# Layer 3 of a four-layer model: the first pair's loads, lower parts and the second pair's casts placed elsewhere

## The edit

The loads of pair 0 for layer 3 (places, x2, the adapter's matrices, gamma and beta) are issued by SyncE at the end of the experts' block, once the last expert's weights have been used. Places, x2, gamma and beta lie in the buffers of the experts' weights (`w1e`, `w2e`), which live on until the end of layer 3; the others have buffers on the right side of the memory. The lower parts of pair 0's results move from GpSimd to VectorE, ahead of VectorE's setup, which moves behind them. In the first step the upper parts of pair 1 are cast by ScalarE after pair 0's input has been kept, instead of before its adapter, and pair 1's one-hot matrices are made on VectorE at the step's end, instead of ahead of pair 0's norm. TensorE waits for the setup at pair 0's second adapter product instead of at its start. Other pairs keep their order.

```diff
--- before.py
+++ after.py
@@ -58,6 +58,9 @@
             layers_0_and_1(nc, t, scratch, keep)
             keep["y_all"] = hold.sb("y_all", [P, NP, Q, (E // 2) * D])
 
+            keep["right"] = make_holder(nc, whole, side="right")
+            keep["w1e"] = hold.sb("w1e", [P, KD * HID])
+            keep["w2e"] = hold.sb("w2e", [P, HC * D])
             keep["l3"] = dict(
                 conv=hold.sb("conv", [P, HC, 4]),
                 taps=hold.sb("taps", [P, 2, HC, 3, P], F32R),
@@ -980,8 +983,8 @@
     with ExitStack() as ctx:
         h = make_holder(nc, ctx)
         w = dict(
-            w1e=h.sb("w1e", [P, KD * HID]),
-            w2e=h.sb("w2e", [P, HC * D]),
+            w1e=keep["w1e"],
+            w2e=keep["w2e"],
             w2hi=h.sb("w2hi", [P, HC, D], F32R),
             w2lo=h.sb("w2lo", [P, HC, D], F32R),
 
@@ -1003,7 +1006,25 @@
         )
         choose_and_gather(nc, t, scratch, keep, w)
         passed_on.close()
-        experts(nc, t, keep, w)
+        right = keep["right"]
+        keep["l3"].update(
+            slot=right.sb("slot", [P, 1]),
+            idx=right.sb("idx3", [1, B], I32),
+            x2=keep["w2e"][:, 0:TILES * D],
+            places=keep["w1e"][:, :].rearrange("p (q n) -> p q n", q=Q),
+            aw1=right.sb("aw1", [P, Q, KD * A3]),
+            aw2=right.sb("aw2", [A3 + 1, Q, D]),
+            ab1=right.sb("ab1", [A3, Q]),
+            gamma=keep["w2e"][:, TILES * D:(TILES + Q) * D].rearrange("p (q d) -> p q d", q=Q),
+            beta=keep["w2e"][:, (TILES + Q) * D:(TILES + 2 * Q) * D].rearrange("p (q d) -> p q d", q=Q),
+            idx_in=right.sem("idx3_in"),
+            const_in=right.sem("const3_in"),
+            x2_in=right.sem("x2_in"),
+            pl_in=right.sem("pl_in"),
+            a_in=right.sem("a_in"),
+            ln_in=right.sem("ln_in"),
+        )
+        experts(nc, t, scratch, keep, w)
 
 
 def choose_and_gather(nc, t, scratch, keep, w):
@@ -1224,7 +1245,7 @@
                         nc.tensor.matmul(bank[6 + half][:], shift[:], bw[0:LR, half * 512:(half + 1) * 512], start=True, stop=True).then_inc(up_done, 1)
 
 
-def experts(nc, t, keep, w):
+def experts(nc, t, scratch, keep, w):
     with ExitStack() as ctx:
         h = make_holder(nc, ctx)
         sb, sem = h.sb, h.sem
@@ -1279,11 +1300,17 @@
         def _(sp):
             sp.dma_start(conv[:], t["L3_conv"]).then_inc(conv_in, 16)
             sp.dma_start(raw, t["L3_ffn_w1"].rearrange("p (a n) -> p a n", a=2 * Q)).then_inc(raw_in, 16)
+            sp.dma_start(l3["slot"][:], t["slot"]).then_inc(l3["const_in"], 16)
+            sp.dma_start(l3["idx"][:], t["itok_B_0_8"].rearrange("(o n) -> o n", o=1)).then_inc(l3["idx_in"], 16)
             with sp.Fori(1, E) as expert:
                 sp.wait_ge(bw_done, 2 * expert)
                 sp.dma_start(w1e[:], t["L2_ffn_w1"][bass.ds(expert, 1), :, :].rearrange("o p n -> p (o n)")).then_inc(w1_in, 16)
                 sp.wait_ge(w2lo_ready, HC * expert)
                 sp.dma_start(w2e[:], t["L2_ffn_w2"][bass.ds(expert, 1), :, :].rearrange("o p n -> p (o n)")).then_inc(w2_in, 16)
+            sp.wait_ge(l3["idx_in"], 16)
+            sp.wait_ge(bw_done, 2 * E)
+            sp.wait_ge(w2lo_ready, HC * E)
+            load_pair_of_layer_3(sp, t, scratch, l3, 0)
 
         @block.gpsimd
         def _(pool):
@@ -1509,6 +1536,31 @@
             weigh_last(E // 2 - 1, 2 * PARTS - 1)
 
 
+def load_pair_of_layer_3(sp, t, scratch, l3, f, put_ready=None, x3_ready=None, ad_done=None, gb_ready=None):
+    first = is_first(f)
+    if not first:
+        sp.wait_ge(put_ready, Q * f)
+    for q in range(Q):
+        for half in range(Q):
+            par = q ^ half
+            sp.dma_start(l3["places"][half * CAP:(half + 1) * CAP, q, :].rearrange("p (e n) -> p e n", e=E // 2),
+                         scratch["places"][bass.ds(f, 1), q, par:E:2, :].to_broadcast([CAP, E // 2, S])).then_inc(l3["pl_in"], 16)
+    if not first:
+        sp.wait_ge(x3_ready, Q * f)
+    sp.dma_start(l3["x2"][:], scratch["x2"][bass.ds(f, 1), :, :].rearrange("o p n -> p (o n)")).then_inc(l3["x2_in"], 16)
+    for q in range(Q):
+        lang = sp.value_load(l3["idx"][0:1, bass.ds(f + NP * q, 1)], min_val=0, max_val=9)
+        if q == 0 and not first:
+            sp.wait_ge(ad_done, Q * f)
+        sp.dma_start(l3["aw1"][:, q, :], t["L3_cond_W1"][bass.ds(lang, 1), :, :].rearrange("o p n -> p (o n)")).then_inc(l3["a_in"], 16)
+        sp.dma_start(l3["aw2"][:, q, :], t["L3_cond_W2"][bass.ds(lang, 1), :, :].rearrange("o p n -> p (o n)")).then_inc(l3["a_in"], 16)
+        sp.dma_start(l3["ab1"][:, q:q + 1], t["L3_cond_b1"][bass.ds(lang, 1), :, :].rearrange("o p n -> p (o n)")).then_inc(l3["a_in"], 16)
+        if q == 0 and not first:
+            sp.wait_ge(gb_ready, f)
+        sp.dma_start(l3["gamma"][:, q, :], t["L3_cond_gamma"][bass.ds(lang, 1), :].to_broadcast([P, D])).then_inc(l3["ln_in"], 16)
+        sp.dma_start(l3["beta"][:, q, :], t["L3_cond_beta"][bass.ds(lang, 1), :].to_broadcast([P, D])).then_inc(l3["ln_in"], 16)
+
+
 def layer_3(nc, t, scratch, keep, out):
 
 
@@ -1519,17 +1571,8 @@
         l3 = keep["l3"]
         conv, taps, wstat = l3["conv"], l3["taps"], l3["wstat"]
         wq1, wq2 = l3["wq"]
-        slot = sb("slot", [P, 1])
-        idx = sb("idx3", [1, B], I32)
+        slot, places, ab1 = l3["slot"], l3["places"], l3["ab1"]
         RING = 3
-
-        x2 = sb("x2in", [P, TILES * D])
-        places = sb("places_b", [P, Q, (E // 2) * S])
-        aw1 = sb("aw1", [P, Q, KD * A3])
-        aw2 = sb("aw2", [A3 + 1, Q, D])
-        ab1 = sb("ab1", [A3, Q])
-        gamma = sb("gamma", [P, Q, D])
-        beta = sb("beta", [P, Q, D])
 
         put = sb("put", [P, Q, E // 2, S], F32R)
         yp = sb("yp", [P, 2, Q, (E // 2) * D], F32R)
@@ -1551,13 +1594,10 @@
         q2 = sb("q2", [P, HC, N], BF16)
         carrier = sb("carrier3", [P, 1])
 
-        const_in = sem("const3_in")
+        x2, aw1, aw2, gamma, beta = (l3[n] for n in ("x2", "aw1", "aw2", "gamma", "beta"))
+        const_in, x2_in, pl_in, a_in, ln_in = (l3[n] for n in ("const_in", "x2_in", "pl_in", "a_in", "ln_in"))
         setup_v = sem("setup3_v")
         setup_p = sem("setup3_p")
-        x2_in = sem("x2_in")
-        pl_in = sem("pl_in")
-        a_in = sem("a_in")
-        ln_in = sem("ln_in")
         yhi_ready = sem("yhi_ready")
         ylo_ready = sem("ylo_ready")
         kept = sem("kept")
@@ -1611,38 +1651,10 @@
 
         @block.sync
         def _(sp):
-            sp.dma_start(idx[:], t["itok_B_0_8"].rearrange("(o n) -> o n", o=1)).then_inc(a_in, 16)
-            sp.dma_start(slot[:], t["slot"]).then_inc(const_in, 16)
-
-            def load(f):
-                first = is_first(f)
-                if not first:
-                    sp.wait_ge(put_ready, Q * f)
-                for q in range(Q):
-                    for half in range(Q):
-                        par = q ^ half
-                        sp.dma_start(places[half * CAP:(half + 1) * CAP, q, :].rearrange("p (e n) -> p e n", e=E // 2),
-                                     scratch["places"][bass.ds(f, 1), q, par:E:2, :].to_broadcast([CAP, E // 2, S])).then_inc(pl_in, 16)
-                if not first:
-                    sp.wait_ge(x3_ready, Q * f)
-                sp.dma_start(x2[:], scratch["x2"][bass.ds(f, 1), :, :].rearrange("o p n -> p (o n)")).then_inc(x2_in, 16)
-                for q in range(Q):
-                    lang = sp.value_load(idx[0:1, bass.ds(f + NP * q, 1)], min_val=0, max_val=9)
-                    if q == 0 and not first:
-                        sp.wait_ge(ad_done, Q * f)
-                    sp.dma_start(aw1[:, q, :], t["L3_cond_W1"][bass.ds(lang, 1), :, :].rearrange("o p n -> p (o n)")).then_inc(a_in, 16)
-                    sp.dma_start(aw2[:, q, :], t["L3_cond_W2"][bass.ds(lang, 1), :, :].rearrange("o p n -> p (o n)")).then_inc(a_in, 16)
-                    sp.dma_start(ab1[:, q:q + 1], t["L3_cond_b1"][bass.ds(lang, 1), :, :].rearrange("o p n -> p (o n)")).then_inc(a_in, 16)
-                    if q == 0 and not first:
-                        sp.wait_ge(gb_ready, f)
-                    sp.dma_start(gamma[:, q, :], t["L3_cond_gamma"][bass.ds(lang, 1), :].to_broadcast([P, D])).then_inc(ln_in, 16)
-                    sp.dma_start(beta[:, q, :], t["L3_cond_beta"][bass.ds(lang, 1), :].to_broadcast([P, D])).then_inc(ln_in, 16)
-
             def body(o, b, f):
-                if f is not None:
-                    load(f)
-
-            sp.wait_ge(a_in, 16)
+                if f is not None and not is_first(f):
+                    load_pair_of_layer_3(sp, t, scratch, l3, f, put_ready, x3_ready, ad_done, gb_ready)
+
             schedule(sp, body)
 
         @block.gpsimd
@@ -1657,9 +1669,6 @@
                                         yp[:, 0, q, cols].bitcast(F32), ALU.subtract).then_inc(ylo_ready, 1)
 
             def body(o, b, f):
-                if is_first(f):
```

(45 more changed lines are left out.)

## What the kernel has to compute

```python
# layer 2, the end
h = gelu(einsum('nekd,edf->nekf', xin, w1))
h = einsum('nekf,efd->nekd', h, w2)
weighted = g[..., None] * h
out = zeros((n * t, d)).at[flat_idx].add(weighted.reshape(-1, d))      # put back to the tokens
x = x + out.reshape(n, t, d).astype(bfloat16)
# layer 3, condition
h = relu(einsum('bsh,bha->bsa', x, W1[language_ids]) + b1[language_ids][:, None, :])
y = x + einsum('bsa,bah->bsh', h, W2[language_ids]) + b2[language_ids][:, None, :]
normed = (y - mean(y)) * rsqrt(var(y) + 1e-5)
y = normed * gamma[language_ids][:, None, :] + beta[language_ids][:, None, :]
# layer 3, feed-forward
h = bit_linear(y, w1)                # 8-bit activations, ternary weights
h = silu(depthwise_conv1d(h, conv_w, conv_b))
x = x + bit_linear(h, w2)
```

## Baseline

| what | value |
|---|---|
| median of 3 runs | 1352.4 us (1347.86 to 1353.61) |
| profiled execution | 1355.39 us, its span 1353.6 us |
| granted TensorE clock, mean of the span | 0.938 |
| busy share: TensorE / VectorE / ScalarE / GpSimd | 88% / 71% / 47% / 23% |
| experts' last instruction ends, layer 3's first one starts | 999.5 us, 999.8 us |
| VectorE's setup at the start of layer 3 | 999.95 to 1003.56 us |
| first product of pair 0 starts | 1038.27 us |
| TensorE busy in 1000 to 1038 us | 12.6 us |
| granted clock in 985 to 1000, 1000 to 1010, 1010 to 1021, 1021 to 1038, 1038 to 1050 us | 1.00, 0.63, 0.87, 0.56, 0.77 |

### One profiled run, no edit

How to read it: one execution, slowest core, us unless ns; L and a number is a source line. 1 busy time by engine, 2 the same in 40 slices (tenths; PEclk the granted TensorE clock), 3 DMA queues, 4 the chain that set the end, 5 groups by cost and what they waited for, 6 DMA issues and landing times. The chain is left out here.

```text
span 1353.6 us, 18826 instructions
## 1 busy us (share of the span) xinstructions
PE 1193.4 (88%) x6002; PEld 922.1 (68%) x6002; DVE 957.0 (71%) x1870; ACT 639.1 (47%) x1152; POOL 317.4 (23%) x280
## 2 busy tenths in 40 slices
PE   2889999999999999775488899999965999999995
PEld 2557777777767677553257778888964777878873
DVE  6867787868686867251868875555545789999875
ACT  2134444444445454432464455555643566656552
POOL 1130504040404131212134133333312111111000
PEclk9889999999999999877669999999986999999997
DMA  6121121212121202000221111110023222223100
GB/s 219 43 63 63 63 79 62 78 62 78 62 78 62 78 17 79 16 1 16 73 89 63 69 63 63 62 62 31 1 75 97 71 64 64 74 75 84 36 16 31
DMA packets 54823, 84.07 MB, mean 62 GB/s; under 512 B 12236, under 2 KB 45020, under 8 KB 50420
## 3 DMA queue, kind: packets, MB, share of 16 engines
q1 hardware_dynamic: 47840, 75.12, 17.7%
q10 hardware_dynamic: 6932, 8.30, 1.8%
HBM read 74.75 MB, written 8.65 MB: 62 GB/s over the span
## 5 line engine op out<-in xcount | busy, mean ns | idle before, releaser
L1491 DVE TENSOR_TENSOR hid_lo<-hid,hid_hi 128x512 fp32r<-128x512 f32 x128 | 93.9, 737 | 99.9 <-ACT hid_hi L1402 99.6
L1401 ACT ACTIVATE hid<-bank 128x512 f32<-128x512 f32 x128 | 76.4, 597 | 130.3 <-PE bank L1327 130.3
L1344 PE MATMUL bank<-w2hi,hid_hi 128*128 128x256 f32 x512 | 130.3, 287 | 4.3 <-ACT hid_hi L1402 4.3
L1986 PE MATMUL bank<-hc_part,taps 128*128 128x512 f32 x504 | 132.5, 407 | 0.0
L1344 PE MATMUL bank<-w2lo,hid_hi 128*128 128x256 f32 x512 | 128.8, 284 | 0.0
L421 ACT ACTIVATE hid<-bank 128x512 f32<-128x512 f32 x64 | 38.2, 596 | 166.5 <-PE bank L769 165.2
L769 PE MATMUL bank<-hg_part,wproj 128*128 128x512 f32 x384 | 111.1, 422 | 4.0 <-DVE hg_part L605 2.7
L1986 PEld LDWEIGHTS bank<-hc_part,taps 128*128 128x128 f32 x504 | 93.3, 190 | 23.3 <-issue 3.2
L1344 PEld LDWEIGHTS bank<-w2hi,hid_hi 128*128 128x128 f32 x512 | 98.2, 192 | 15.4 <-ACT hid_hi L1402 7.6
L769 PE MATMUL bank<-du_part,wfc 128*128 128x512 f32 x384 | 104.9, 414 | 0.6 <-DVE wfc L611 0.6
L769 PE MATMUL bank<-xa_part,w 128*128 128x512 f32 x384 | 101.0, 402 | 4.5 <-DVE xa_part L743 4.2
(11 more groups left out here) (261 smaller groups left out, 2637.1 us busy)
## 6 DMA issues: line engine op xcount, KB each, us to landing
w1raw<-in_L_ffn_w SPq DMA_DIRECT2D x8, 1024.0 KB, 4.8
w2raw<-in_L_ffn_w SPq DMA_DIRECT2D x8, 1024.0 KB, 4.8
w1e<-in_L_ffn_w SPq DMA_DIRECT2D x8, 1024.0 KB, 4.8
w2e<-in_L_ffn_w SPq DMA_DIRECT2D x8, 1024.0 KB, 4.8
places_b<-places SPq DMA_DIRECT2D x32, 256.0 KB, 4.8
xc<-in_xp SPq DMA_DIRECT2D x16, 258.0 KB, 4.0
xu<-in_xp SPq DMA_DIRECT2D x16, 256.0 KB, 3.3
xd<-in_xp SPq DMA_DIRECT2D x16, 256.0 KB, 3.5
```

Of the source, the lines that this page charges most:

```text
L1344: nc.tensor.matmul(sums_of(place, i), hid_hi[:, g % 2, i * P:(i + 1) * P], wpart[:, c, :], start=c == 0 and i % 2 == 0 and wpart is w2hi, ...
L1401: nc.scalar.activation(hid[:, g % 2, :], bank[g % 2][:], ACT.Gelu_apprx_tanh)
L1491: nc.vector.tensor_tensor(hid_lo[:, g % 2, :], hid[:, g % 2, :], hid_hi[:, g % 2, :].bitcast(F32), ALU.subtract).then_inc(lo_ready, 1)
L1986: return nc.tensor.matmul(out, lhsT, rhs, start=start, stop=stop)
```

## Forecast, written ahead of the run

TensorE waits while a serial chain sets the first product of layer 3's first pair. About 6.8 us gained less 0.4 lost gives 6.4 us, so 1346.0 us, 1341.5 to 1350 in 8 of 10 cases.

## On the chip

The kernel needs nearly the same time, 0.37% less.

The kernel with the change takes 1345.0 us (median, 1343.44 to 1351.18) against 1351.27 us before, with 17 runs of each. The ratio is 0.9963 with a 95% interval of 0.9953 to 0.9973, which is 5.0 us faster (3.6 to 6.4); the two medians stand 6.3 us apart. The profiled executions differ by more, 1353.6 against 1343.9 us of span, because layer 3's block opened at 999.77 us in the one and at 996.04 us in the other. The change touches little ahead of that point, and in the six profiles of this study it lay anywhere between 992.5 and 999.8 us. The profiled execution of the kernel before, 1355.39 us, is longer than all 17 of its runs here, and the profile that opens earliest, at 992.46 us, is of a kernel that is slower than before; so the early openings of the changed kernels are no sign of a gain ahead of layer 3.

The account below looks back on a forecast made before the run.

Parts of the forecast that it names:

- The first term: Layer 3's first pair, opening to second residual: put-back starts near 1002.9, second residual ends 6.5 to 7.2 us earlier.
- the lower clock: First pair's put-back on TensorE: runs at the lower clock throughout, part of the way to nothing remaining, 1353 us.
- The second term: First pair, residuals to VectorE's beta step: late GpSimd power makes it 13.0 us against 12.6, a loss of 0.4 us.
- a way to no gain at all: First pair's norm: GpSimd's pieces collide with VectorE's norm and stretch; with other costs nothing remains, 1353 us; slower 0.03.
- The third term: First pair, beta step to first product: nothing changes, and the second pair's matrices fit under that product.

## Afterwards

### Why the forecast of a small gain held, and which of its terms missed

Times after "the opening" are counted from the first instruction of layer 3's block. A residual is the adding of the put-back's result to x; the scale step (which adds 1e-5 to the variance), the gamma step and the beta step are VectorE's last three of the norm. GpSimd's pieces are the four subtractions that make the second pair's lower parts, and its power is the reciprocal root that the beta step needs.

**The main cause.** The kernel became 5.0 us faster because the loads for layer 3's first pair were already in the memory when layer 3's block opened. Before, TensorE waited 11.65 us for one-hot matrices whose places had to be loaded first, and the put-back of the first pair started 9.6 us after the opening; with the change it starts at 2.8 us, and the first product, ahead of which TensorE has no other pair's products to run, at 33.2 us instead of 38.5. With the loads put back into layer 3's block and all else changed, the kernel was 2.7 us slower than before (ratio 1.0020, 1.0009 to 1.0032). With the early loads alone, every order as before, the first product came at 33.3 us, which is 5.2 of the 5.3 us, and the kernel was 3.5 us faster (ratio 0.9974, 0.9963 to 0.9985). Of these 5.2 us, 3.8 were there at the second residual (12.9 us against 16.7), and 1.4 came between it and the beta step (11.2 us against 12.6), as the second pair's matrices, whose places now land sooner, no longer held up the norm.

**What the forecast was, and what came.** It named 1346.0 us, a gain of 6.4 us: the residuals 6.5 to 7.2 us earlier, 0.4 us lost between them and the norm's beta step, nothing changed behind it. Measured are 1345.0 us and a gain of 5.0 us by the ratio. The direction and the place of the gain held; the 6.4 us are too many by about 1 us at the first product, where 5.3 us were gained. That the two medians lie 6.3 us apart, close to 6.4, is therefore in part luck.

**The first term, the earlier residuals, was mis-sized.** The start of the put-back was forecast at 3.1 us after the opening and came at 2.8. But the residuals came 5.9 us earlier, not 6.5 to 7.2, because the put-back took 6.52 us, where the forecast carried over at most the 5.62 us that it took before. TensorE's granted clock had fallen to 0.50 during its idle 4.8 us, and the put-back's first 5.5 us ran at this level (1.2 GHz); before, after an idle time of 11.65 us, the clock was back at 1.00 some 3.5 us into the put-back. With twelve products put on TensorE to bridge the gap, the clock stayed at 1.00 and the same put-back took 4.05 us. The forecast had named the lower clock as one of the ways to a smaller gain, but its sum gave it no time. It also let VectorE's setup hold up the residuals, with 3.6 us from a stretch in which GpSimd ran beside it. Alone the setup took 1.6 us and ended 1.5 us ahead of the first residual's operand.

**The second term, the gain given back at the norm, held in size (0.6 us, forecast 0.4), but another wait ended last.** The forecast let VectorE's beta step wait for GpSimd's power, which stands behind GpSimd's four pieces. The power was indeed late: it ended 12.8 us after the residuals, with the beta step forecast at 13.0. But VectorE was not standing still: its scale step took 1.10 us instead of 0.17 and its gamma step 2.75 instead of 1.67 beside those pieces, and the gamma step ended 13.1 us after the residuals, 0.3 us later than the power. The sum had no term for this stretching, which the forecast had named only as a way to no gain at all. With the second pair's casts back in their old place, ahead of the first pair's adapter, GpSimd's pieces ended ahead of both steps, the steps took 0.17 and 1.67 us, and the first product came 1.9 us earlier. This takes away the stretching and the late power together and does not tell the two apart; they lie so close that either would have cost most of the 2 us. And moving the second pair's matrices gave nothing beyond the early loads: with the early loads alone, and the matrices in their old place, it was 11.2 us from the residuals to the beta step, as with the casts put back, since the matrices took 1.42 us within VectorE's wait for the adapter.

The Trainium skill, "SBUF — State Buffer", section "SBUF: two separate sides", says that VectorE and GpSimd share a pair of memory ports, which an instruction of GpSimd, or one of VectorE that runs in a two-port mode or has two inputs in SBUF while GpSimd's reads SBUF, locks for its whole length while the other one waits. The trace agrees: the scale step and the gamma step, which has two inputs in SBUF, were stretched, while the statistics, with one input, took 1.41 us beside the same pieces and 1.40 us without them. In which mode the scale step ran, the trace does not show.

**The third term, nothing changed behind the beta step, held.** From there to the first product it was 9.21 us after and 9.22 us before, and the second pair's matrices fitted under the first product.

**What the forecast did not speak of.** Behind the first product TensorE has two waits of 3.3 us in each profile, one for the second pair's input and one some 50 us before the end, and whether the clock falls behind them differs. From the first product to the end of the kernel it took 314.7 us with the change and 314.3 us with the loads put back into layer 3's block, without a fall behind either wait; 315.3 us before the change, with one fall; and 316.9 to 317.4 us with the early loads alone, with the casts put back and with the twelve products, with two falls each. The fall behind the first of these waits shows as 1.6 us: the second and third pairs' input transposes stood 36.4 us apart with the change and 38.0 us apart with the early loads alone. That is why the kernels with the casts put back and with the twelve products, whose first product came 1.9 and 2.4 us earlier than with the change, show a layer 3 of 348.2 and 348.1 us against 347.9 us. Whether these falls belong to a kernel or to an execution was not tested, as each kernel has one profile. The times of single runs speak for the execution: of the eight runs with the twelve products, three took 1341.4 to 1342.0 us at a mean granted clock of 0.943 to 0.945, and five took 1344.4 to 1348.5 us at 0.939 to 0.942.

The Trainium skill, "TensorE: Matmul & The Clock Gate", section "What's actually happening", says that the hardware's watch on TensorE runs freely and does not begin with the kernel, so that the same code meets the change of level at other places from run to run. The profiles here agree as far as they go: the first of these waits was followed by a clock of 1.00 in three of the kernels and by about 3.4 us at 0.50 in the other three.

### What to carry to other kernels

Where a new stage opens with loads that wait for nothing in it, issue them in the stage before, into buffers that it has finished with: here that alone brought 5.2 of 5.3 us at the first product. Before moving work, look at what the work behind it will then run beside: here casts moved on ScalarE put GpSimd's pieces beside VectorE's norm, and two of its steps grew by 2.0 us. And a start that is brought forward does not bring forward the end by the same amount where TensorE's granted clock is at its lower level: the put-back started 6.8 us earlier, and the residuals behind it ended 5.9 us earlier.

### What the runs showed of the hardware

- After TensorE's last product of the experts the clock stayed at 1.00 for a while and fell to 0.50 before the put-back. It rose again 5.5 us into the put-back after an idle time of 4.8 us (5.7 us with the casts put back), 4.1 us into it after 7.6 us (the early loads alone), 3.5 us after 11.65 us (before the change) and 4.6 us after 14.0 us (the loads put back into layer 3's block). So a shorter wait did not bring a shorter stretch at the lower level.
- Four VectorE casts of 128x6 took 2.44 us beside GpSimd's pieces and 0.39 us without them; the matrices of 128x1024 (two of them) took 3.28 and 3.43 us where such pieces ran beside them and 1.42 us without.
- Twelve bridging products kept the clock at 1.00 and cut the put-back by 2.5 us. The kernel's median did not follow (1345.4 us against 1345.0 us), but its eight runs, 1341.4 to 1348.5 us, scatter by more than that.
